# Seven products for eight in every up projection of a residual two-layer expert kernel

### Which function is being tuned?

```python
def _dense(x, wi, wo):
    return jax.nn.relu(x @ wi) @ wo
s0, s1, s2 = (_dense(x, share_wi[i], share_wo[i]) for i in range(3))      # all tokens
out_a = relu(x @ expert_wi[type_idx]) @ expert_wo[type_idx]               # by batch
out_b = relu(x @ expert_wi[type_idx + 1]) @ expert_wo[type_idx + 1]
expert_out = out_a * wa + out_b * wb
gi = concatenate([expert_out[:, 0], s0[:, 0], s1[:, 0], s2[:, 0]])        # token 0 of each batch
g = softmax(relu(gi @ gate_w1) @ gate_w2)
x = x + expert_out * g[0] + s0 * g[1] + s1 * g[2] + s2 * g[3]
h = gelu(x @ fc1_w.T + fc1_b)
x = x + concatenate([h @ fc2_w.T + fc2_b, h @ experts_w[indices].T + experts_b[indices]])
```

### What does the change do?

The up projection of two hidden blocks by two 512-token tiles over two blocks of width is taken as one 2 by 2 block product with Strassen's scheme (the form with shared sums): 7 products of 3 matmuls in place of 8. The work is now 48 steps, one for each pair of hidden blocks, network and batch, and a step is 7 up products for the next step between 8 down products for this one. The sums of weights (4 of 128 x 128 a pair) and the low parts of the weights go to GpSimd; the sums of tokens (4 of 128 x 512 a batch and layer) to VectorE or GpSimd; five sums of products a step to VectorE. P1 is copied from PSUM by ScalarE, since it is used twice. Weights and sums have no room beside all the shared experts' outputs: those go to a DRAM tensor as they are made and come back for the mixture, whose third term and whose sum with the tokens are now ScalarE's and GpSimd's. There is one bank more for the up projection (three), and one bank serves the gate and the turning of the results. The core of the diff:

```diff
+    PRODUCTS = {"P1": (W_A11, X_B11, 0, True, False), "P2": (W_A12, X_B21, 0, False, True),
+                "P6": (W_S2, X_T2, 1, True, True), "P7": (W_S3, X_T3, 1, True, False),
+                "P4": (W_A22, X_T4, 1, False, True), "P5": (W_S1, X_T1, 2, True, False),
+                "P3": (W_S4, X_B22, 2, False, True)}
+    ORDER = ["P1", "P6", "P2", "P7", "P5", "P4", "P3"]
...
+            def weight_sums(m, j):
...
+                pool.tensor_tensor(s1, a21, a22, ALU.add).then_inc(w_sums, 1)
+                pool.tensor_tensor(s3, a11, a21, ALU.subtract).then_inc(w_sums, 1)
+                pool.wait_ge(w_sums, before + 1)
+                pool.tensor_tensor(s2, s1, a11, ALU.subtract).then_inc(w_sums, 1)
+                pool.wait_ge(w_sums, before + 3)
+                pool.tensor_tensor(s4, a12, s2, ALU.subtract).then_inc(w_sums, 1)
+
+            def up_low(m, j):
+                pool.wait_ge(wu_hi_done, set_count(m, j))
+                pool.tensor_tensor(wu_lo[:, j, :, :], stage_up[:, j, 1:8, :], wu_hi[:, j, :, :].bitcast(f32),
+                                   ALU.subtract).then_inc(wu_ready, 1)
...
+            def up(s, name):
...
+                if s and name == "P6":
+                    pe.wait_ge(sum_done, sum_count(s - 1, "21"))
+                if s and name == "P5":
+                    pe.wait_ge(sum_done, sum_count(s - 1, "12"))
+                if name == "P2":
+                    pe.wait_ge(p1_saved, s + 1)
+                if name == "P7":
+                    pe.wait_ge(sum_done, sum_count(s, "U2"))
+                if name == "P4":
+                    pe.wait_ge(sum_done, sum_count(s, "U3"))
+                if name == "P3":
+                    pe.wait_ge(sum_done, sum_count(s, "22"))
...
+            for it in range(NS):
+                up(it + 1, "P1")
+                down(it, "11", 0)
...
+                up(it + 1, "P6")
+                down(it, "11", 1)
...
+                up(it + 1, "P2")
+                down(it, "21", 0)
...
+                up(it + 1, "P7")
+                down(it, "21", 1)
...
+                up(it + 1, "P5")
+                down(it, "22", 0)
+                up(it + 1, "P4")
+                down(it, "22", 1)
+                up(it + 1, "P3")
...
+                down(it, "12", 0)
...
+                down(it, "12", 1)
+            for n in range(1, 4):
+                turn_y(1, n)
...
+            def total(s, name):
+                if name == "U2":
+                    dve.wait_ge(p1_saved, s + 1)
+                    dve.wait_ge(up_done, up_count(s, "P6"))
+                    if s:
+                        dve.wait_ge(sum_done, sum_count(s - 1, "12"))
+                    out_, ps, other = u2, up_ps[1], p1_copy
+                elif name == "U3":
+                    dve.wait_ge(up_done, up_count(s, "P7"))
+                    dve.wait_ge(sum_done, sum_count(s, "U2"))
+                    out_, ps, other = u3, up_ps[1], u2
...
+                dve.tensor_tensor(out_[:, :], ps[:, :], other[:, :], ALU.add).then_inc(sum_done, 1)
+
+            def low(s, blk):
+                dve.wait_ge(hi_done, made_count(s, blk))
...
+                if s < L1_STEP:
+                    src = {"11": up_ps[0], "22": c22, "21": c21, "12": c12}[blk]
+                    dve.scalar_tensor_tensor(out=hid_lo[:, n, :], in0=src[:, :], scalar=0.0, in1=hi, op0=ALU.max,
+                                             op1=ALU.subtract).then_inc(hid_ready, 1)
...
+            for it in range(NS):
...
+                if s < NS:
+                    total(s, "U2")
+                low(it, "12")
...
+                if s < NS:
+                    low(s, "11")
...
+                if it in MIX_EARLY:
+                    mixture(*MIX_EARLY[it])
+                if s < NS:
+                    total(s, "U3")
+                    total(s, "22")
+                    total(s, "21")
...
+                if s < NS:
+                    low(s, "22")
...
+                if s < NS:
+                    total(s, "12")
+                    low(s, "21")
...
+                if it in MIX:
+                    mixture(*MIX[it])
+                if it in MIX_LATE:
+                    mixture(*MIX_LATE[it])
+                if it in X_SPLIT and X_SPLIT[it][0] == 3:
+                    x_lows(*X_SPLIT[it])
```

More of the change, by code:

```diff
@@ new lines, in residual_moe_program @@
+    PASSES = [(0, 0, "share", 0), (0, 1, "share", 0), (1, 0, "share", 1), (1, 1, "share", 1),
+              (2, 0, "first", None), (3, 0, "second", None), (4, 0, "share", 2), (4, 1, "share", 2),
+              (5, 1, "first", None), (6, 1, "second", None), (7, 0, "last", None), (7, 1, "last", None)]
+    NP = len(PASSES)
+    NS = J * NP
+    FIRST_PASS = [0, 2, 4, 5, 6, 8, 9, 10]
+    NSETS = len(FIRST_PASS)
+    L1_SET = NSETS - 1
+    L1_PASS = FIRST_PASS[L1_SET]
+    L1_STEP = J * L1_PASS
@@ new lines, in residual_moe_program, with half @@
+        rows_raw, rows_turned = (stage_dn[:, 2 * i:2 * i + 2, :].rearrange("p f d -> p (f d)") for i in range(2))
+        rows_v = rows_turned.rearrange("p (f c) -> p f c", f=NF)
+        def half(j, i):
+            return stage_up[:, j, 4 * i:4 * i + 4, :].rearrange("p s c -> p (s c)")
+        MIX_ORDER = [[0, 1, 2, 3], [0, 2, 3, 1]]
+        one = [back[:, i, :] for i in range(4)]
+        MIX_HOME = [[one, one, one[:3] + [None], one],
+                    [one, [half(0, 0), half(0, 1), half(1, 0), None],
+                     [half(1, 1), half(2, 0), half(2, 1), spill[:, 0, :]],
+                     [half(3, 0), half(3, 1), spill[:, 1, :], spill[:, 2, :]]]]
@@ new lines, in residual_moe_program, with x_home, x_whole_of @@
+        X_BATCH = [0, 1, 0, 1]
+        def x_home(q):
+            if q == 1:
+                return spill[:, 0, :], spill[:, 1, :], x_raw[:, 1, :], spill[:, 3, :]
+            return tuple(mix[:, TB * X_BATCH[q] + t, k, :] for t in range(TB) for k in range(DK))
+        def x_whole_of(q, op):
+            b11, b21, _, b22 = x_home(q)
+            t1, t2, t3, t4 = (back[:, i, :] for i in range(4))
+            return {X_B11: b11, X_B21: b21, X_B22: b22, X_T1: t1, X_T2: t2, X_T3: t3, X_T4: t4}[op]
@@ L137, in residual_moe_program @@
-        rows_loaded = sem("rows_loaded")
+        up_ps = [bank(f"up_ps{i}") for i in range(3)]
+        out_ps = [[bank(f"out_ps{t}{k}") for k in range(DK)] for t in range(TB)]
+        aux_ps = bank("aux_ps")
+        x_loaded = [sem(f"x_loaded{t}") for t in range(2 * TB)]
+        x_blocks = [sem(f"x_blocks{t}") for t in range(TB)]
+        up_loaded = [sem(f"up_loaded{j}") for j in range(J)]
+        dn_loaded = [sem(f"dn_loaded{j}") for j in range(J)]
+        up_raw_in = [sem(f"up_raw_in{i}") for i in range(2)]
@@ L138, in residual_moe_program @@
+        dn_raw_in = [sem(f"dn_raw_in{i}") for i in range(2)]
+        up_turned = sem("up_turned")
+        dn_turned = sem("dn_turned")
+        rows_in = sem("rows_in")
+        rows_done = sem("rows_done")
         idx_loaded = sem("idx_loaded")
@@ L184, in residual_moe_program @@
[L184 to L201, removed]
@@ L244, in residual_moe_program @@
[L244 to L262, removed]
+        GATE_STEPS = 5
@@ L278, in _, with load_pair_down @@
[L278 to L281, removed]
+                        .then_inc(up_loaded[j], 16)
+            def load_pair_down(j, wi, wo):
+                cols = slice(2 * j * P, (2 * j + 2) * P)
+                sp.dma_start(stage_dn[:, 2 * j:2 * j + 2, :], wo[cols, :].rearrange("(f p) d -> p f d", p=P))\
+                    .then_inc(dn_loaded[j], 16)
@@ new lines, in _ @@
+            for it in range(NS):
+                p, j = divmod(it, J)
+                if j == 0 and p and PASSES[p - 1][2] == "share":
+                    hold(p - 1, 1)
+                if it == 1:
+                    sp.wait_ge(first_a_ready, 1)
+                    sp.wait_ge(first_s_ready, 1)
+                    load_pair(0, *source(1))
+                    sp.wait_ge(wd_ready, 1)
+                    load_pair_down(0, *source(1))
+                    sp.wait_ge(wu_ready, 1)
+                    load_pair(1, *source(1))
+                if it - 1 in UP_SPLIT and UP_SPLIT[it - 1][0] + 1 < L1_SET:
+                    m, n = UP_SPLIT[it - 1]
+                    sp.wait_ge(wu_ready, set_count(m, n))
+                    load_pair(n, *source(m + 1))
+                if it - 1 in DN_SPLIT and DN_SPLIT[it - 1][0] + 1 < L1_SET:
+                    m, n = DN_SPLIT[it - 1]
+                    sp.wait_ge(wd_ready, set_count(m, n) + 1)
+                    load_pair_down(n, *source(m + 1))
+                if it == 30:
+                    load_back(0, 0)
+                if it - 1 in MIX and MIX[it - 1][1] < 3:
+                    load_back(0, MIX[it - 1][1] + 1)
+                if it in (33, 34, 36, 37):
+                    load_raw((33, 34, 36, 37).index(it))
+                if it == 38:
+                    load_back(1, 0)
+                if it in (39, 40, 41):
```

(201 more changed lines are left out.)

991 lines of the change are left out of this document (524 added, 467 removed).

### What does the profiler show before the change?

How to read it: one execution, slowest core, us unless ns; L and a number is a source line. 1 busy time by engine, 2 the same in 40 slices (tenths; PEclk the granted TensorE clock), 3 DMA queues, 4 the chain that set the end, 5 groups by cost and what they waited for, 6 DMA issues and landing times.

```text
span 540.9 us, 6323 instructions
## 1 busy us (share of the span) xinstructions
PE 535.1 (99%) x2376; PEld 442.1 (82%) x2376; DVE 275.6 (51%) x461; ACT 180.5 (33%) x310; POOL 0.9 (0%) x8
## 2 busy tenths in 40 slices
PE   8999999999999999999999999999999999999997
PEld 6888888888888888888888888888888888888885
DVE  3642545432325523334543552563569879978443
ACT  4422224322224422223422432432344464333331
POOL 0000000000000000000000000000000000000000
PEclk9999999999999999999999999999999999999999
DMA  8955000400000050000040031016000000000211
GB/s 218 210 117 157 1 2 0 134 23 1 0 0 1 2 154 0 0 0 0 0 156 0 1 101 55 0 29 127 2 0 2 0 0 21 1 1 15 64 38 40
DMA packets 52829, 22.64 MB, mean 42 GB/s; under 512 B 24388, under 2 KB 52804, under 8 KB 52804
## 3 DMA queue, kind: packets, MB, share of 16 engines
q1 hardware_dynamic: 52804, 22.31, 15.7%
HBM read 20.20 MB, written 2.10 MB: 41 GB/s over the span
## 4 chain that ended last, share of the span: by engine, by line
PE 97%; DMA 1%; SPq 1%; DVE 0%; ACT 0%; issue 0%
PE hid_ps L371 16%; PE out_ps L371 16%; PE out_ps L372 16%; PE out_ps L373 16%; PE hid_ps L372 16%; PE hid_ps L373 16%; DMA stage<-in_L_cond_share_wo_dram 1%; PE turn_ps L411 1%; SPq L271 0%; DVE share_out L700 0%; DVE w_lo L638 0%; PE out_ps L429 0%; PE out_ps L419 0%; PE hid_ps L411 0%; ACT w_hi L525 0%; DVE hid_lo L623 0%
## 5 line engine op out<-in xcount | busy, mean ns | idle before, releaser
L623 DVE SCALAR_TENSOR_TENSOR hid_lo<-hid_ps,hid_hi 128x512 fp32r<-128x512 f32 x160 | 110.6, 691 | 193.1 <-ACT hid_hi L510 192.8
L510 ACT ACTIVATE hid_hi<-hid_ps 128x512 fp32r<-128x512 f32 x160 | 95.6, 598 | 229.0 <-PE hid_ps L373 228.8
L371 PE MATMUL hid_ps<-x_hi,w_hi 128*128 128x512 f32 x382 | 149.9, 392 | 0.1
L371 PE MATMUL out_ps<-hid_hi,w_hi 128*128 128x512 f32 x384 | 149.4, 389 | 0.0
L373 PE MATMUL out_ps<-hid_hi,w_lo 128*128 128x512 f32 x384 | 149.4, 389 | 0.0
L372 PE MATMUL out_ps<-hid_lo,w_hi 128*128 128x512 f32 x384 | 149.4, 389 | 0.0
L373 PE MATMUL hid_ps<-x_hi,w_lo 128*128 128x512 f32 x382 | 148.7, 389 | 0.0
L372 PE MATMUL hid_ps<-x_lo,w_hi 128*128 128x512 f32 x382 | 148.6, 389 | 0.0
L371 PEld LDWEIGHTS hid_ps<-x_hi,w_hi 128*128 128x128 f32 x382 | 71.7, 188 | 15.5 <-DVE hid_lo L623 0.5
L373 PEld LDWEIGHTS out_ps<-hid_hi,w_lo 128*128 128x128 f32 x384 | 72.1, 188 | 15.0
L371 PEld LDWEIGHTS out_ps<-hid_hi,w_hi 128*128 128x128 f32 x384 | 72.1, 188 | 15.0
(11 more groups left out here) (63 smaller groups left out, 124.5 us busy)
## 6 DMA issues: line engine op xcount, KB each, us to landing
stage<-in_L_cond_expert_wi_dram SPq DMA_DIRECT2D x8, 512.0 KB, 4.6
stage<-in_L_cond_expert_wo_dram SPq DMA_DIRECT2D x4, 1024.0 KB, 8.1
stage<-in_L_cond_share_wi_dram SPq DMA_DIRECT2D x4, 512.0 KB, 5.0
stage<-in_L_cond_share_wo_dram SPq DMA_DIRECT2D x2, 1024.0 KB, 8.3
out_dram<-mix SPq DMA_DIRECT2D x8, 256.0 KB, 2.3
mix<-in_x_dram SPq DMA_DIRECT2D x24, 64.0 KB, 2.6
stage<-in_L_cond_share_wi_dram SPq DMA_DIRECT2D x8, 128.0 KB, 4.1
stage<-in_L_cond_share_wo_dram SPq DMA_DIRECT2D x4, 256.0 KB, 4.9
```

The source lines that it names most:

```text
L371: pe.matmul(ps, hi_w, hi_m, start=start, stop=False)
L510: act.activation(hid_hi[:, g % RING, :], hid_ps[g % 2][:, :], ACT.Relu).then_inc(hi_done, 1)
L623: dve.scalar_tensor_tensor(out=hid_lo[:, g % RING, :], in0=hid_ps[g % 2][:, :], scalar=0.0, in1=hid_hi[:, g % RING, :].bitcast(f32), op0=A ...
```

### How long did it take before?

| what | value |
|---|---|
| time, median of 3 runs | 543.09 us |
| span of the profiled execution | 540.9 us |
| PE busy | 535.1 us, 99%, 2376 instructions |
| VectorE (DVE) busy | 275.6 us, 51% |
| ScalarE (ACT) busy | 180.5 us, 33% |
| GpSimd (POOL) busy | 0.9 us |
| DMA | 22.64 MB, mean 42 GB/s |
| chain that ended last | PE 97% |

### What did the forecast say?

The prediction took TensorE to bound the kernel: 543 us, less 32.5 for removed matmuls, plus 6 at the start, 3 at the end and 11 in steps 37 to 44, gives 530 us, range 517 to 545.

### Faster or slower?

The kernel now needs 4.7% more time.

The kernel takes 569.63 us (median of 4 runs, 567.15 to 569.83) against 543.37 us before: 1.0468 times the time before, 95% interval 1.044 to 1.0497. It is slower by 26 us, where 13 us less was forecast. The profile is of the execution that took 567.15 us, 2.5 us under the median.

A forecast was written before the change was run, and what follows sets the result against it.

The forecast's parts named there:

- What the change removes: Over 48 steps, 144 of the 1152 up matmuls leave TensorE's path at 0.226 us each, saving 32.5 us.
- An undisturbed step does not stall: In a 10.2 us step, VectorE's 6.2 us stays beside the path; each sum has about 2 us before TensorE needs it.
- The strongest rival: Over 48 steps, GpSimd and VectorE contend for SBUF; sums come 0.5 us late or more, about 556 us; slower: 0.14.
- Steps 37 to 44, 10 to 12 us: Mixture, token splits and turned weights share VectorE with 6.2 us a step, in the Gelu steps too, costing 10 to 12 us.
- 1.2 us for 512 columns: Estimated time of one GpSimd operation on 512 columns, from 0.29 us measured for 128 x 128.
- the pair of weight blocks: GpSimd's work on a pair of weight blocks, estimated at some 4.5 us, in about 32 of the 48 steps.
- The start, 6 us: Before the first sums, a dozen VectorE operations of 0.69 us on tokens add about 6 us.
- the end, 3 us: After the last product, four turns through one bank instead of two add about 3 us to a 6 us tail.

### Why was the prediction wrong?

The main cause of the slower time: at the passage from layer 0 to layer 1 two helper engines have more work in a step than a step lasts, and that work stands in front of what TensorE needs. VectorE has the mixture in the queue of its sums of products, and GpSimd makes layer 1's tokens before layer 1's weights. In the six steps 37 to 42 of 48 TensorE lost 37.5 us against its pace. Leaving the mixture out took the time from 569.6 to 546.2 us; moving seven token operations from GpSimd to VectorE took it to 559.7; both at once to 540.1, 0.6% under the kernel before, with the mixture missing.

- **What the change removes: right.** The prediction took 144 matmuls at 0.226 us off the path, 32.5 us. Away from the passage the trace shows the old pace: 134 matmuls in 30 us from 210 to 240 us, and in the first 32 steps a loss of 4.4 us in all.
- **An undisturbed step does not stall: right.** Five sums and four low parts a step, 6.2 us of VectorE in 10.2, are hidden. The strongest rival was that GpSimd and VectorE slow each other in every step, 0.5 us or more, for 556 us. They do slow each other (the low part from SBUF took 788 ns in the mean, that from PSUM 690), but TensorE lost only 4.4 us in the first 32 steps. The outcome was on the rival's side, by another mechanism; how much the slowing adds at the passage no run separates.
- **Steps 37 to 44, 10 to 12 us: this is the step that failed.** The prediction saw that VectorE, busy 18 of 20 us there before the change, would have the mixture, token work and its sums of products to do, and put 10 to 12 us on it. Steps 37 to 44 lost 39 us, and steps 32 to 36, for which there was no term, 4. The place was right and the size was not, since the work was not added up by step. VectorE is busy 38.7 us in steps 40 to 42, which at full pace last 30.6, and TensorE lost 20.7 us there; without the mixture VectorE is busy 28.4 us in them and TensorE lost 4.5.
- **Where the work stands in the queue was not priced either.** TensorE has about three products, 2 us, between the sum's input and its use, and 0.7 us of that is the sum itself, so a stretch of 2.2 us of mixture plus 2.2 us of waiting for ScalarE and GpSimd in front of it comes out as a wait of 2 to 3.6 us. With VectorE doing the mixture alone, spreading four operations of two blocks over the step, with no work taken away, brought their waits from 3.8 and 2.9 us to 0.2 and 0.6. But the loss in steps 40 to 47 fell only from 22.9 to 20.5 us and the time from 561.8 to 558.7, with overlapping intervals: VectorE was then busy 15.3 of the 16.4 us of step 42, and TensorE waited for the next tokens instead.
- **GpSimd's load was priced by the weights alone.** The prediction's 1.2 us for 512 columns was near (1.27 us undisturbed, 1.34 in the mean), the pair of weight blocks dearer than its 4.5 us (0.47 to 0.56 us for each of four sums, 2.43 and 1.34 us for the low parts: 5.9 us). But in steps 37 and 38 it also has four token sums (6.1 us) and seven token low parts (9.7 us): with two pairs of weights 28 us in two steps of 10.2. In steps 37 to 39 it is busy 36.0 us, where three steps at full pace last 30.6. The prediction had no term for it. This is amount rather than order, though GpSimd's own order was not tried: with ScalarE's conversion of the weights moved behind the hidden block the time stayed, 569.4 us, and TensorE waited 8.6 us for the token parts instead; with the seven low parts on VectorE GpSimd was busy 27.7 us in steps 37 to 39, and the loss in steps 38 and 39 fell from 13.9 to 5.9 us.
- **Each wait was priced without what follows it.** Behind five of the six waits of 2 us or more the granted clock of the stretch is lower (0.50 from 475 to 480 us, the lower of the two levels, 1.2 GHz for 2.4) and matmuls start 0.43 us apart, not 0.23; behind the one of 2.5 us at 473.6 us the pace was full at once. These matmuls cost 4.6 us in steps 38 and 39 and 4.6 us in steps 41 and 42, over a quarter of what was lost there.
- **The start, 6 us, and the end, 3 us: roughly right.** The first product came 2.8 us later, and the first step's up products lost 7.0 us where the kernel before lost 1.0 before its first down product (18 matmuls in 5.05 us): 8.8 us together. The prediction named VectorE's work on the tokens; of the 7.0 us about 3.5 are three waits, 2.9 of them for VectorE, and about 2 us are matmuls at half clock (0.50 from 15 to 20 us), so that the size is near in part by luck. The end grew by 3.1 us in this profile; in the profiles of all six later runs it was 1.8 us longer than before.

What stays open: how the 23 us of the mixture divide between the amount of VectorE's work, its place in the queue and the waiting for ScalarE and GpSimd. VectorE's 38.7 us in three steps of 10.2 put, as an estimate, some 8 of the 20.7 us lost there down to the amount alone. With VectorE alone doing the mixture the time fell by 7.8 us, which takes away the waiting and eight additions of GpSimd and adds 6 us of work, so no part is measured by itself. Nor were the 3 us that step 40 loses tried; about 2 of them lie at the gate's small matmuls, before which TensorE waited 1.34 us for two small VectorE operations that took 3.38 us.

### What carries over to other kernels?

A spare engine is spare only in the steps where its queue is short: add up each helper's work step by step, at the passages above all, and not over the span; and do not read its share from a stretch in which the main engine stands still, for a step that waits is longer and the share looks smaller. When a fused scheme puts one engine's result into the middle of every step, anything else in that engine's queue must be shorter than the slack of one such result; place it in single operations between the results, and let no such engine wait there for a chain through two others. But moving or spreading work in a queue for the most part only moves the wait, as long as the engine that is late has the same amount to do.

### What did the runs show of the hardware?

GpSimd's two-input operation on 128 x 512 float32 took 1.27 us where VectorE's took 0.69, 1.84 times as long. The Trainium skill, "GPSIMD Engine Reference", section 3.1, measures 1.96 times for an add of 2048 columns; the trace agrees nearly.

The two engines hold each other up unevenly. VectorE's low part with both inputs in SBUF took up to 2.54 us and 788 ns in the mean beside GpSimd's work, where the kernel before, with GpSimd idle, took 692 ns for one with both inputs in SBUF; two small operations on 128 x 128 that took 0.28 us each before took 3.38 us together; sums with one input in PSUM stayed at 0.69 us; and GpSimd's 1.27 us became 1.75. The Trainium skill, "GPSIMD Engine Reference", section 1, says that GpSimd's SBUF interfaces are shared with VectorE, with contention when VectorE's instruction has two SBUF inputs or runs in a 2-port mode; the trace agrees for the former by the 788 ns against 692, and no run here isolates the latter.
